# Down projection's last chunks by token half, a wait per scatter half, indices copied ahead, last rows awaited by the sync engine

## The edit

The last two of the four down chunks are issued first for token half 0 and then for half 1, instead of both halves within each chunk. VectorE copies the indices of a tile as soon as the rows of the tile before have landed, ahead of its wait for the down projection, and signals it with a new semaphore `sidx_ok`. The scatter waits for the indices, then for ScalarE's half before its first DMA and for VectorE's half before its second one. The DMAs of the last tile signal a new semaphore `last_rows`, for which the sync engine waits; GpSimd's two waits at the end are gone.

```diff
@@ sync engine, end of its program
             for e in range(2, NE + 1):
                 next_weights(e)
+            sp.wait_ge(last_rows, SUB * DMA)
@@ GpSimd
-            def scatter(n):
-
-                pool.wait_ge(yd_ok, n + 2)
-                pool.wait_ge(ya_ok, n + 2)
-                pool.sem_inc(pool_gate, 1)
-                for sub, landed in enumerate((scattered_a, scattered_b)):
+            def scatter(n, landed_on=(scattered_a, scattered_b)):
+
+                pool.wait_ge(sidx_ok, n + 1)
+                for sub, (scaled, landed) in enumerate(zip((ya_ok, yd_ok), landed_on)):
+                    pool.wait_ge(scaled, n + 2)
+                    pool.sem_inc(pool_gate, 1)
                     pool.indirect_dma_start(
                         out=out, out_offset=bass.IndirectOffsetOnAxis(ap=s_idx[:, sub:sub + 1], axis=0),
                         in_=ybuf[:, sub, :], in_offset=None, compute_op=ALU.add).then_inc(landed, DMA)
...
-            scatter(pool.snap(total) - 1)
-            pool.wait_ge(scattered_a, (pool.snap(total) + 1) * DMA)
-            pool.wait_ge(scattered_b, (pool.snap(total) + 1) * DMA)
+            scatter(pool.snap(total) - 1, (last_rows, last_rows))
@@ VectorE
             def outputs_b(t):
 
-                dve.wait_ge(y_ps, t * SUB + 2)
                 dve.wait_ge(scattered_a, t * DMA)
                 dve.wait_ge(scattered_b, t * DMA)
+                c = dve.snap(scol, min_val=0, max_val=(NE * MAX_TILES - 1) * SUB)
+                v.tensor_copy(s_idx[:, :], idx_all[:, bass.ds(c, SUB)]).then_inc(sidx_ok, 1)
+                dve.wait_ge(y_ps, t * SUB + 2)
                 dve.wait_ge(wt_ok, t + 2)
-                c = dve.snap(scol, min_val=0, max_val=(NE * MAX_TILES - 1) * SUB)
-                v.tensor_copy(s_idx[:, :], idx_all[:, bass.ds(c, SUB)])
                 c = dve.snap(wcol, min_val=0, max_val=NE * MAX_TILES * SUB * NE - NE)
                 v.tensor_scalar(ybuf[:, 1, :], O[1][:, 0:D], w_tok[:, bass.ds(c + NE, 1)], None, ALU.mult).then_inc(yd_ok, 1)
@@ TensorE
-            def down(t, par, ic):
+            def down(t, par, ic, subs=range(SUB)):
 
                 pe.wait_ge(hlo_ok, t * IC + (ic + 1))
                 w = slice(down0 + ic * D, down0 + (ic + 1) * D)
-                for sub in range(SUB):
+                for sub in subs:
...
-                for ic in range(IC):
+                for ic in range(IC - 2):
                     down(t, par, ic)
+                for sub in range(SUB):
+                    for ic in range(IC - 2, IC):
+                        down(t, par, ic, (sub,))
```

More of the change, by code:

```diff
@@ L255, in build @@
                  "gathered xg_free ghi_ok glo_ok gu_ps silu_ok h_free hhi_ok hlo_ok y_ps ya_ok yd_ok "
-                 "wt_ok scattered_a scattered_b pool_gate dve_gate pe_gate act_gate whi_ok "
+                 "wt_ok scattered_a scattered_b pool_gate dve_gate pe_gate act_gate whi_ok sidx_ok last_rows "
                  "first_slots first_low first_right first_ps first_in rest_right")
@@ L264, in build @@
          gathered, xg_free, ghi_ok, glo_ok, gu_ps, silu_ok, h_free, hhi_ok, hlo_ok, y_ps, ya_ok, yd_ok,
-         wt_ok, scattered_a, scattered_b, pool_gate, dve_gate, pe_gate, act_gate, whi_ok,
+         wt_ok, scattered_a, scattered_b, pool_gate, dve_gate, pe_gate, act_gate, whi_ok, sidx_ok, last_rows,
          first_slots, first_low, first_right, first_ps, first_in, rest_right) = [sems[n] for n in names.split()]
```

## The program it belongs to

```python
probs = jax.nn.softmax(x @ router_w.T, axis=-1)
w = _top_p_weights(probs, 0.9)            # 0 where an expert isn't kept
for e in range(n_exp):                    # 8
    g = jax.nn.silu(x @ gate_w[e].T)      # 256 -> 512
    u = x @ up_w[e].T
    y = g * u @ down_w[e].T               # 512 -> 256
    out = out + y * w[:, e:e + 1]
# result: x + attention(layernorm(x)) + out
```

## Baseline

| | |
|---|---|
| Time, median of 3 runs | 728.93 us (727.97 to 729.03) |
| Profiled execution | 728.76 us, span 726.9 us |
| TensorE matmul busy | 699.5 us (96%) |
| TensorE weight load busy | 653.3 us (90%) |
| VectorE busy | 493.7 us (68%) |
| ScalarE busy | 421.7 us (58%) |
| GpSimd busy | 354.1 us (49%) |
| Share of TensorE in the chain that ended last | 90% |

### Its profile

The page is one execution under the profiler, slowest core; times in us unless marked ns, Lnnn a source line. Parts: engine busy times, 40 slices in busy tenths (PEclk is TensorE's granted clock), DMA queues, the critical chain, the costliest instruction groups (busy, mean ns, idle before and its releaser), DMA issues.

```text
span 726.9 us, 19061 instructions
## 1 busy us (share of the span) xinstructions
PE 699.5 (96%) x6664; PEld 653.3 (90%) x6665; DVE 493.7 (68%) x1135; ACT 421.7 (58%) x999; POOL 354.1 (49%) x297
## 2 busy tenths in 40 slices
PE   8989999999999988999999999999999999999992
PEld 7768888888888867999999999999999999999992
DVE  5798898988988876656557557556656656657551
ACT  4756667666666626556556556556545556556551
POOL 3073331423334334555655565555656565556652
PEclk9999999999999989999999999999999999999997
DMA  4412130312214221635535445434534535533342
GB/s 147 146 31 60 60 116 12 105 58 59 82 34 134 56 73 36 157 65 108 105 59 118 89 64 120 88 62 104 103 59 102 102 64 104 102 66 59 59 59 28
DMA packets 51290, 59.13 MB, mean 81 GB/s; under 512 B 9280, under 2 KB 47680, under 8 KB 51264
## 3 DMA queue, kind: packets, MB, share of 16 engines
q0 software_dynamic: 19200, 26.64, 22.4%
q1 hardware_dynamic: 32064, 32.16, 14.9%
HBM read 37.15 MB, written 21.63 MB: 81 GB/s over the span
## 4 chain that ended last, share of the span: by engine, by line
PE 90%; DVE 5%; issue 2%; ACT 1%; DMA 0%; POOL 0%; DVEq 0%; ACTq 0%; POOLq 0%
PE A L1200 12%; PE A L1201 11%; PE A L1202 11%; PE ring L1200 10%; PE ring L1201 10%; PE ring L1202 10%; PE ring L1275 4%; PE ring L1248 3%; PE S L1200 3%; PE S L1202 3%; PE S L1201 3%; PE A L1472 3%; PE S L1248 1%; PE ring L1258 1%; PE A L1342 1%
## 5 line engine op out<-in xcount | busy, mean ns | idle before, releaser
L469 POOL DMA_INDIRECT out<-ybuf,s_idx x98 | 158.5, 1617 | 77.7 <-DVE ybuf L1112 60.6
L459 POOL DMA_INDIRECT xg<-gather_table,g_idx x98 | 98.8, 1008 | 107.7 <-ACT g_idx L710 92.4
L1138 DVE TENSOR_TENSOR h_lo<-h,h_hi 128x256 fp32r<-128x256 f32 x196 | 83.4, 425 | 81.6 <-ACT h_hi L742 81.5
L742 ACT ACTIVATE h_hi<-h 128x256 fp32r<-128x256 f32 x196 | 81.9, 418 | 65.5 <-DVE h L1134 62.6
L1200 PE MATMUL ring<-w_hi,h_hi 128*128 128x256 f32 x392 | 114.0, 291 | 1.6 <-DVE h_lo L1138 1.4
L1200 PE MATMUL A<-gT_hi,w_hi 128*128 128x256 f32 x392 | 109.4, 279 | 0.3 <-DVE gT_lo L1100 0.3
L1201 PE MATMUL ring<-w_lo,h_hi 128*128 128x256 f32 x392 | 109.3, 279 | 0.0
L1202 PE MATMUL ring<-w_hi,h_lo 128*128 128x256 f32 x392 | 109.3, 279 | 0.0
L1201 PE MATMUL A<-gT_lo,w_hi 128*128 128x256 f32 x392 | 109.1, 278 | 0.0
L1202 PE MATMUL A<-gT_hi,w_lo 128*128 128x256 f32 x392 | 109.1, 278 | 0.0
L1200 PEld LDWEIGHTS ring<-w_hi,h_hi 128*128 128x128 f32 x392 | 73.7, 188 | 2.6 <-DVE h_lo L1138 2.2
(11 more groups left out here) (257 smaller groups left out, 1995.4 us busy)
## 6 DMA issues: line engine op xcount, KB each, us to landing
w_raw<-wffn SPq DMA_DIRECT2D x72, 192.0 KB
xa<-x SPq DMA_DIRECT2D x8, 512.0 KB, 4.6
gather_table<-xna SPq DMA_DIRECT2D x8, 512.0 KB, 3.1
xr<-x SPq DMA_DIRECT2D x8, 512.0 KB, 4.4
out<-yout SPq DMA_DIRECT2D x8, 512.0 KB, 3.2
out<-ybuf,s_idx POOLq DMA_INDIRECT x100, 3.9
xg<-gather_table,g_idx POOLq DMA_INDIRECT x98
w_raw<-wqk_nat SPq DMA_DIRECT2D x1, 512.0 KB, 4.8
```

What stands on the lines that cost most here:

```text
L459: pool.indirect_dma_start(out=xg[:, sub, :], out_offset=None, in_=table, in_offset=bass.IndirectOffsetOnAxis(ap=g_idx[:, sub:sub + 1], axi ...
L469: pool.indirect_dma_start(out=out, out_offset=bass.IndirectOffsetOnAxis(ap=s_idx[:, sub:sub + 1], axis=0), in_=ybuf[:, sub, :], in_offset= ...
L742: a.activation(h_hi[:, ic, :], h[:, ic, :], ACT.Copy).then_inc(hhi_ok, 1)
L1138: v.tensor_tensor(h_lo[:, ic, :], h[:, ic, :], h_hi[:, ic, :].bitcast(F32), ALU.subtract).then_inc(hlo_ok, 1)
```

## A guess before measuring

TensorE, never idle in the expert stage, was taken as the bound, leaving gains only behind its last matmul: 728.93 - 1.4 (0.9 scatters, 0.5 GpSimd's finish) + 0.2 (new order) = 727.7 us; range 726.5 to 729.3.

## Measured

Run time stayed within half a per cent, down by 0.48%.

The changed kernel takes 725.59 us (median of 6 runs, 724.60 to 725.73) against 728.95 us (median of 6, 727.97 to 729.74): a ratio of 0.9952, with a 95% interval of 0.9939 to 0.9965. The profiled execution took 725.70 us, with a span of 723.9 us instead of 726.9 us.

What follows compares the result with a forecast made beforehand.

Steps and rivals of the forecast that it cites:

- Who waits for the last rows: End of the program: the last rows must land in either case; GpSimd's earlier finish was given 0.5 us.
- The earlier scatters: Tail behind the last matmul: first scatter at 714.24 instead of 715.21, second at 716.14 instead of 717.07; 0.9 us saved.
- The 0.05 us that it estimated for the added wait: Between the last tile's two scatters: the second follows after 1.55 + 0.30 us, plus 0.05 us for the added wait.
- The copy of the indices: VectorE's tail: the 0.17 us copy leaves its path, but that half is ready in time anyway.
- The forecast's sum: Sum of gains 1.4 us: 0.9 from the scatters, 0.5 from GpSimd's earlier finish.
- The price of the new order: Mid-stage, TensorE's weight loads needing VectorE's last h_lo: slack falls from 0.45 to 0.11 us, costing 0.1 to 0.2 us over 48 tiles.
- the way that it named to the slower side: TensorE's sequencer needs the semaphore 0.17 us earlier; 48 tiles stall 0.06 us each, 2.9 us lost, 730.4 us; slower 0.12.

## Afterwards

### Why the prediction was right on the scatters and wrong on the moved wait

**The main cause.** What made the kernel 3.4 us faster (725.59 us against 728.95, ratio 0.9952, interval 0.9939 to 0.9965) was above all one moved wait. At its end GpSimd runs a drain that takes 5.67 us; before, it stood behind GpSimd's own wait for the last rows to land, and now the sync engine waits and the drain runs beside the landing. The drain is still there; what is gone from the end is the wait for the landing. With that wait given back to GpSimd and all else left changed, the kernel took 727.73 us, and its span behind the last matmul grew from 10.39 to 12.48 us. With only that wait moved in the old kernel, that stretch shrank from 13.54 to 11.43 us, and the kernel took 726.90 us where the old one took 728.71 beside it. Both ways it is 2.1 us, two thirds of the 3.15 us by which the stretch became shorter.

**Who waits for the last rows: the step that failed.** The prediction said that it matters little, since the rows have to land in either case, and put 0.5 us on it. It measured 2.1 us. The 0.5 us had no row behind it. The argument looked at the landing as the end of the program, but the rows of before had landed by 720.9 us and the span ended at 726.9. The 6 us between them were left unexplained, though the instructions at the end of the program were in the trace to be read: GpSimd's drain from 721.1 to 726.8. A wait ahead of such a piece of work adds its own length to the end; here it was 2.3 us, from the end of the second scatter (718.62) to 720.9. Beside the drain, which ended later than the landing in any case, it added nothing.

**The rival that it isn't the engine, but the order of wait and drain.** With a drain written ahead of the wait, both on GpSimd, the kernel took 725.90 us against 725.59, and the drain behind the wait took 0.05 us. So nearly all of the gain is there without the sync engine; its part is to leave GpSimd free to drain.

**The earlier scatters: right in size.** By the three matmuls that the first token half no longer has to wait for, and by a wait per half, the first scatter was to start 0.88 us behind the last matmul and the second 2.78 us. They start at 0.86 and 2.72 us, 0.99 us earlier than before, where 0.9 was forecast. The 0.05 us that it estimated for the added wait did not show: the second scatter follows the first by 1.86 us before and after. The parts can be told apart: with the old order of the chunks the stretch behind the last matmul was 0.40 us longer, with one wait for both halves 0.77 us longer. The two parts overlap: without the wait per half, VectorE's half decides, which ends the same in either order, and of the 0.99 us only 0.28 are left. These 0.28 us fit VectorE's half, which ends 0.29 us earlier behind the last matmul (0.74 us instead of 1.03), since the copy of the indices and two waits no longer stand right ahead of it.

**The copy of the indices: judged too narrowly.** The prediction said that taking it off VectorE's path is worth nothing, since VectorE's half is ready in time anyway. But the first scatter reads the copied indices too. In the kernel before, the copy ended at 713.93 us, 0.57 us behind the last matmul; in the changed kernel ScalarE's half, for which the first scatter waits, ends 0.06 us behind it. With the copy left in its old place the first scatter would have had to wait for it, by an estimate from these two figures about 0.5 us longer. No run moved the copy alone, so its share is argued and not shown. The forecast's sum did not suffer, since the change has the copy early.

**The price of the new order: sized too high.** The prediction put 0.1 to 0.2 us on TensorE's waiting for the last chunk's `h_lo`, since its slack falls from 0.45 to 0.11 us per tile. It cost nothing. From ScalarE's scaling of the fourth tile to that of the last one, 45 tiles later, it is 396.10 us in the changed kernel and 396.10 us with the old order put back, and TensorE is busy 100 of 100 us between 600 and 700. So the way that it named to the slower side, a stall of 0.06 us in each of 48 tiles, did not happen; the slack measured in one such tile is 0.11 us, as forecast, and it was enough.

**The sum.** The moved wait (2.1 us) and the earlier scatters (1.0 us) make up the 3.15 us that the tail lost. The last matmul's end lay between 712.6 and 713.6 us in the profiles of all eight kernels, with the old order as with the new one, so the 0.2 us between that and the 3.36 us of the medians are within what one execution differs from another.

### What to carry to other kernels

Read the trace to its very last record: if time is left behind the last landing, ask what each engine still does there, and whether it could have begun before. An engine with a long drain should not wait for the last data ahead of it: let an idle engine wait, or drain ahead of the wait. Before a copy is moved off a path, ask who else reads what it writes. Where one engine ends a tail that another could start, a wait per half and the order of the last chunks are worth looking at even if they change nothing in the steady part.

### What the runs showed of the hardware that was not expected

GpSimd's drain at the end of this program, which issued about 200 indirect DMAs, takes 5.67 us even when all their rows have landed. The one at the program's start, from the kernel before, takes 0.19 us:

```profile
L1583 POOLq DRAIN  x1: 187/187/187, 0.4 to 0.4; - x1
```

The other drains at the start take 7 to 10 ns. Those at the end took 0.12 us (the sync engine, 7 ns after the change), 0.49 (ScalarE), 0.50 (VectorE), 1.00 (TensorE's weight load) and 5.67 us (GpSimd). Of the long ones, those of ScalarE, VectorE and TensorE end with the last operation of their engine; only GpSimd's goes on with no operation of the engine under way and no row left to land. The Trainium skill, VectorE: DVE Perf Modes, "The DRAIN you can't avoid", gives the drains of the runtime's preamble and postamble as about 12 ns, constant, on all five engines. Whether the drains here are of that kind isn't shown, as the profile puts them on lines of this kernel's program; at its start those of four engines lie near the figure, at its end all but the sync engine's after the change are far above it, and for this kernel the measurement decides.

A second drain right behind the first took 0.05 us. A drain put ahead of the last tile's scatter shortened the last one: it ended 2.3 us behind the last scatter instead of 5.9, and the kernel took 724.23 us although that scatter started 1.85 us later. So 3.6 of the 5.9 us do not come from the last two scatters, and they can be paid earlier. Whether they are made up by the indirect DMAs before, grow with their number, or are the price of the first long drain whatever went before, stays open. So does whether the 2.3 us that are left are the landing: the sync engine's wait ended at 721.9 us in that run and the drain at 722.0, which fits it and doesn't show it.
